# A two-layer attention and mixture kernel: softmax tiles transposed in 32 x 32 blocks by VectorE and completed by a trip through DRAM, instead of by identity products on TensorE

## The diff under test

`turn` and `keep_turned` are gone. VectorE transposes a tile of probabilities in 32 x 32 blocks (`turn_probs`, 128 x 1024 in one instruction) into `turned`, which holds a pair of tiles. SyncE stores the pair in DRAM (`store_probs`, 1 MB) and loads it back in four transfers of 32 partitions (`load_probs`), which brings the blocks to their partitions; `weigh` reads `probT`, of which there is now one buffer. The columns of a pair now stand in blocks of 64, and ScalarE and VectorE put them back in order when they move the context to `ctxT`. The orders of calls of all five engines in the loop over steps are new, and the loop begins at -5 and ends at N0 + 5. `scale_outputs` and `outputs` can now serve tiles whose left half ScalarE scales, but with all eight tiles in `LEFT_BY_DVE` the division of that work is as before. In the order of SyncE the loads of weights and queries stand between the transfers of probabilities. The diff, with the orders cut to one stretch of TensorE's and one of VectorE's:

```diff
+LEFT_BY_DVE = (0, 1, 2, 3, 4, 5, 6, 7)
+LOADS = 4
+def by_tile(half):
+    return half.rearrange("p (t a j) -> p a t j", t=2, a=4)
+def by_block(ps):
+    return ps[:, 0:2 * P].rearrange("p (a t j) -> p a t j", a=4, t=2)
...
-        probT = [m.sbuf(f"probT{k}", [P, TPB, 2 * P]) for k in range(2)]
+        probT, turned = m.sbuf("probT", [P, 4, TPB, 64]), m.sbuf("turned", [P, 4, TPB, 2, 32])
...
+        probs_dram = [nc.dram_tensor(f"probs_dram{k}", (P, 4, 512), F32, kind="Internal").ap() for k in range(2)]
...
-                def turn(n, t, h):
-                    if n not in steps:
-                        return
-                    pe.wait_ge(probs_made, 2 * (TPB * n + t) + h + 1)
-                    ps = claim(ring, ("probT", n, t, h), probT_kept, 16 * n + 2 * t + h + 1)
-                    for c in range(4):
-                        last = pe.transpose(ps[:, c * P:(c + 1) * P],
-                                            prob[t % 2][:, (4 * h + c) * P:(4 * h + c + 1) * P], ident[:, :])
-                    last.then_inc(probs_turned, 1)
-
                 def weigh(n, g):
...
-                    pe.wait_ge(probT_kept, 16 * n + 4 * g + 4)
+                    pe.wait_ge(probs_moved, 16 * LOADS * (4 * n + g + 1))
                     ps = claim(ring, ("ctx", n, g), ctx_ready, 4 * n + g + 1)
                     for k in range(TPB):
-                        last = pe.matmul(ps[:, 0:2 * P], vs[n % 2][:, k, :], probT[g % 2][:, k, :],
+                        last = pe.matmul(ps[:, 0:2 * P], vs[n % 2][:, k, :], probT[:, :, k, :],
                                          start=(k == 0), stop=(k == TPB - 1))
...
+                def store_probs(n, g):
...
+                    k = 4 * n + g
+                    sp.wait_ge(probs_turned, 2 * k + 2)
+                    if k >= 2:
+                        sp.wait_ge(probs_moved, 16 * LOADS * (k - 1))
+                    sp.dma_start(probs_dram[k % 2].rearrange("p b q -> p (b q)"),
+                                 turned[:, :, :, :, :].rearrange("p b k t j -> p (b k t j)")).then_inc(probs_stored, 16)
+
+                def load_probs(n, g):
...
+                    sp.wait_ge(probs_stored, 16 * (k + 1))
+                    if k:
+                        sp.wait_ge(ctx_made, k)
+                    for b in range(4):
+                        sp.dma_start(probT[32 * b:32 * b + 32, :, :, :].rearrange("r a k q -> r a (k q)"),
+                                     probs_dram[k % 2].rearrange("(a r) b q -> b r a q", a=4)[b]).then_inc(probs_moved, 16)
...
                 def softmax(n, t, c):
...
                     if k >= 2:
-                        act.wait_ge(probs_turned, 2 * (k - 2) + c + 1)
+                        act.wait_ge(probs_turned, k - 1)
...
-                def keep_turned(n, t, h):
-                    if n not in steps:
-                        return
-                    g = 4 * n + t // 2
-                    act.wait_ge(probs_turned, 16 * n + 2 * t + h + 1)
-                    if g >= 2:
-                        act.wait_ge(ctx_made, g - 1)
-                    act.activation(probT[g % 2][:, 4 * h:4 * h + 4, (t % 2) * P:(t % 2 + 1) * P],
-                                   ring.home["probT", n, t, h][:, :].rearrange("p (c q) -> p c q", c=4),
-                                   ACT.Copy).then_inc(probT_kept, 1)
...
+                def turn_probs(n, t):
...
+                    v.wait_ge(probs_made, 2 * k + 2)
+                    if t % 2 == 0 and k:
+                        v.wait_ge(probs_stored, 16 * (k // 2))
+                    v.transpose(turned[:, :, :, t % 2, :].rearrange("p b k j -> p k b j"),
+                                prob[t % 2][:, :].rearrange("p (k b r) -> p k b r", k=TPB, b=4))\
+                        .then_inc(probs_turned, 1)
...
-                for i in range(-3, N0 + 3):
+                for i in range(-5, N0 + 5):
...
                     scores(i - 1, 4, 0)
-                    turn(i - 1, 3, 1)
+                    values(i, 4, 1)
                     scores(i - 1, 4, 1)
                     scores(i - 1, 5, 0)
-                    batch_work(i - 2, 1)
                     scores(i - 1, 5, 1)
                     weigh(i - 1, 0)
+                    make_y(i, 0)
+                    scores_by_key(i - 1, 4)
                     sum_by_key(i - 1, 3)
...
                     gate_values(i + 2, 3, 1)
-                    lower_y(i + 2, 0)
+                    turn_probs(i + 1, 2)
+                    turn_probs(i + 1, 3)
                     find_largest(i + 1, 4, 0)
+                    find_largest(i + 1, 4, 1)
+                    find_largest(i + 1, 5, 0)
+                    find_largest(i + 1, 5, 1)
+                    join_largest(i + 1, 4)
```

More of the change, by code:

```diff
@@ L1 @@
 from contextlib import ExitStack
+from itertools import product
 import math
@@ L93, in idle_products, with gated_left, scaled @@
         pe.matmul(ps[:, 0:P], ident[:, :], ident[:, :], start=True, stop=True)
+def gated_left(n, t):
+    return len(LEFT_BY_DVE) * n + sum(u <= t for u in LEFT_BY_DVE)
+def scaled(n, t, c):
+    return 2 * (TPB * n + t) + c + 1 - gated_left(n, t)
 def both(pair, cols=slice(None)):
@@ L293, in peak_scores @@
                     b = n // HS
-                    if t == 0 and hh == 0 and c == 0:
+                    if t == 0:
                         pe.wait_ge(q_split, n + 1)
                         pe.wait_ge(ks_ready, 2 * (b + 1))
[L297 to L301, removed]
+                    for hh, c in product(range(2), range(2)):
+                        ps = claim(ring, ("peaks", n, t, hh, c), peaks_taken, 32 * n + 4 * t + 2 * hh + c + 1)
+                        rows = slice(64 * hh + 32 * c, 64 * hh + 32 * c + 32)
+                        pe.matmul(ps[:, :], qs[n % 2][rows, t * P:(t + 1) * P].bitcast(F32R),
+                                  ks_of[b % 2][rows, c * 512:(c + 1) * 512].bitcast(F32R),
+                                  start=True, stop=True).then_inc(peaks_made, 1)
                 def values(n, t, c):
@@ L367, in scores_by_key @@
                     b = n // HS
[L368 to L374, removed]
+                    if k == 0:
+                        pe.wait_ge(q_shifted, 2 * n + 2)
+                    for hh, c in product(range(2), range(2)):
+                        ps = claim(ring, ("scT", n, k, hh, c), exps_made, 32 * n + 4 * k + 2 * hh + c + 1)
+                        rows = slice(64 * hh + 32 * c, 64 * hh + 32 * c + 32)
+                        pe.matmul(ps[:, :], ks_of[b % 2][rows, k * P:(k + 1) * P].bitcast(F32R),
+                                  qs[n % 2][rows, c * 512:(c + 1) * 512].bitcast(F32R), start=True, stop=True)\
+                            .then_inc(scT_made, 1)
                 def sum_by_key(n, k):
@@ L501, in _ @@
                 qk_products()
-                for i in range(-3, N0 + 3):
+                for i in range(-5, N0 + 5):
+                    peak_scores(i, 1)
+                    sum_by_key(i - 1, 0)
+                    outputs(i - 2, 5, 0)
+                    scores_by_key(i - 1, 1)
+                    values(i, 2, 0)
+                    values(i, 2, 1)
+                    peak_scores(i, 2)
+                    sum_by_key(i - 1, 1)
+                    scores_by_key(i - 1, 2)
+                    outputs(i - 2, 5, 1)
+                    outputs(i - 2, 6, 0)
+                    peak_scores(i, 3)
+                    sum_by_key(i - 1, 2)
+                    peak_scores(i, 4)
+                    outputs(i - 2, 6, 1)
+                    outputs(i - 2, 7, 0)
+                    outputs(i - 2, 7, 1)
+                    batch_work(i - 2, 1)
@@ L571, in _ @@
                     scores(i, 1, 0)
                     scores(i, 1, 1)
+                    weigh(i - 1, 2)
                     turn_peaks(i, 0)
+                    turn_peaks(i, 1)
+                    outputs(i - 1, 1, 1)
+                    values(i + 1, 0, 0)
+                    values(i + 1, 0, 1)
                     outputs(i - 1, 2, 0)
+                    scores(i, 2, 0)
+                    scores(i, 2, 1)
                     outputs(i - 1, 2, 1)
-                    turn_peaks(i, 1)
@@ L600, in _ @@
                     scores(i, 3, 1)
+                    make_y(i, 1)
+                    values(i + 1, 1, 1)
                     outputs(i - 1, 4, 0)
[L602 to L609, removed]
@@ L681, in store_queries, with load_queries @@
                         sp.dma_start(q_dram[b % 2][:, rows, q * 512:(q + 1) * 512], kf[:, :]).then_inc(q_stored, 16)
-                def load_queries(n):
-                    if n not in steps:
+                def load_queries(n, first=False):
+                    if n not in steps or n == 0 and not first:
                         return
@@ L693, in load_queries, with load_values @@
                             sp.dma_start(qf[rows, :], q_dram[n // HS % 2][2 * h + hh, :, :]).then_inc(q_loaded, 16)
-                def load_values(n):
```

(130 more changed lines are left out.)

285 lines of the change are left out of this document (91 added, 194 removed).

## The program it belongs to

```python
# x: (4, 1024, 128), H = E = 8, P = 128
gate_v, gate_o = _get_sel_gate(x, sel_v_w, rs), _get_sel_gate(x, sel_o_w, rs)   # top 2 of 8 per head
q = einsum('bsd,hpd->bhsp', x, q_w); k = einsum('bsd,hpd->bhsp', x, k_w)
xv = einsum('bsd,hedp->bshep', x, v_w)
v = einsum('bshep,bshe->bhsp', xv, gate_v)
att = softmax(einsum('bhqp,bhkp->bhqk', q, k) * SCALE, axis=-1)                 # 1024 x 1024 per head
ctx = einsum('bhqk,bhkp->bqhp', att, v)
out = einsum('bshep,hepd->bsd', ctx[:, :, :, None, :] * gate_o[..., None], o_w)
```

## The kernel as it stood

| what | value |
|---|---|
| time, median of 3 runs | 3137.17 us (3132.07 to 3143.18) |
| span of the profiled execution | 3102.4 us |
| TensorE busy (products) | 2958.3 us, 95% |
| VectorE busy | 2183.4 us, 70% |
| ScalarE busy | 1926.7 us, 62% |
| GpSimd busy | 1838.9 us, 59% |
| DMA traffic | 124.71 MB, mean 40 GB/s |
| mean granted TensorE clock | 0.979 |

### One profiled run, no edit

One profiled execution on the slowest core, in us unless ns is written; L12 is line 12 of the kernel. 1 busy time (PEld: TensorE's weight loads), 2 busy tenths in 40 slices (PEclk: granted clock), 3 DMA queues, 4 the chain that ended last, 5 costly groups with the idle time before them and its releaser, 6 DMA issues. The chain is left out here.

```text
span 3102.4 us, 53399 instructions
## 1 busy us (share of the span) xinstructions
PE 2958.3 (95%) x17672; PEld 2071.1 (67%) x17672; DVE 2183.4 (70%) x4152; ACT 1926.7 (62%) x4366; POOL 1838.9 (59%) x2333
## 2 busy tenths in 40 slices
PE   4999999999999999999999999999999987899998
PEld 2666666666666666666666666666667675567675
DVE  7777888877778888777788887777777655235243
ACT  1576666676667666666666666666666743353634
POOL 2466666676666666676766676666666645433330
PEclk7899999999999999999999999999999989899999
DMA  5000001100100011001000110011001011233222
GB/s 171 21 22 23 22 22 33 32 23 26 44 26 22 23 32 33 23 23 37 29 22 22 33 32 23 23 37 29 23 22 40 16 42 44 65 96 104 86 77 87
DMA packets 140048, 124.71 MB, mean 40 GB/s; under 512 B 28662, under 2 KB 122304, under 8 KB 139680
## 3 DMA queue, kind: packets, MB, share of 16 engines
q1 hardware_dynamic: 127312, 88.75, 10.2%
q0 software_dynamic: 10160, 30.17, 3.1%
q10 hardware_dynamic: 2304, 2.36, 0.4%
HBM read 97.47 MB, written 29.28 MB: 41 GB/s over the span
## 5 line engine op out<-in xcount | busy, mean ns | idle before, releaser
L1340 DVE TENSOR_REDUCE m_peaks<-m_ring 128x1 f32<-128x512 f32 x1024 | 636.7, 681 | 95.3 <-PE m_ring L299 95.1
L1072 ACT ACTIVATE m_expA<-m_ring 128x512 f32<-128x512 f32 x1024 | 536.3, 607 | 120.5 <-PE m_ring L372 102.3
L933 POOL TENSOR_TENSOR m_vprod<-m_vprod 128x512 f32<-128x512 f32 x256 | 334.3, 1306 | 451.5 <-DVE m_vprod L1353 327.1
L1043 ACT ACTIVATE m_prob<-m_ring,m_negs 128x512 f32<-128x512 f32 x512 | 350.8, 691 | 285.9 <-DVE m_negs L1388 285.4
L943 POOL TENSOR_TENSOR m_oprod<-m_oprod 128x512 f32<-128x512 f32 x256 | 329.4, 1287 | 258.9 <-ACT m_oprod L1012 255.2
L350 PE MATMUL m_ring<-m_probT,m_vs 128*128 128x256 f32 x2048 | 464.4, 380 | 5.8 <-DVE m_vprod L1353 5.2
L350 PEld LDWEIGHTS m_ring<-m_probT,m_vs 128*128 128x128 f32 x2048 | 386.3, 190 | 68.4 <-issue 13.3
L1378 DVE TENSOR_REDUCE m_negs<-m_ring 128x1 f32<-128x512 f32 x512 | 344.3, 684 | 115.3 <-PE m_ring L105 113.2
L1353 DVE TENSOR_TENSOR m_vprod<-m_ring,m_gate 128x512 f32<-128x512 f32 x512 | 342.2, 687 | 112.4 <-PE m_ring L105 99.5
L1053 ACT ACTIVATE m_probT<-m_ring 128x512 f32<-128x512 f32 x512 | 294.0, 610 | 63.2 <-PE m_ring L338 61.8
L1012 ACT ACTIVATE m_oprod<-m_ring,m_go 128x128 f32<-128x128 f32 x1024 | 292.0, 372 | 34.6 <-PE m_ring L105 23.7
(11 more groups left out here) (322 smaller groups left out, 5558.3 us busy)
## 6 DMA issues: line engine op xcount, KB each, us to landing
m_wraw<-in_v_w SPq DMA_DIRECT2D x32, 512.0 KB, 4.1
m_qf<-q_dram SPq DMA_DIRECT2D x128, 128.0 KB, 2.7
m_wraw<-in_o_w SPq DMA_DIRECT2D x32, 512.0 KB, 4.3
q_dram<-m_kf SPq DMA_DIRECT2D x24, 256.0 KB, 4.4
listed<-in_pad SPq DMA_DIRECT2D x6, 897.0 KB, 11.5
m_xg<-listed SPq DMA_DIRECT2D x39, 138.0 KB
m_rows<-answers SPq DMA_DIRECT2D x8, 512.0 KB, 4.1
sums_dram<-m_sumsT ACTq DMA_DIRECT2D x128, 18.0 KB
```

What stands on the lines that cost most here:

```text
L933: vchain(pool.tensor_tensor(vprod[:, 0:512], vprod[:, 0:512], vprod[:, 512:1024], ALU.add))
L1043: act.activation(prob[t % 2][:, c * 512:(c + 1) * 512], ring.home["scores", n, t, c][:, :], ACT.Exp, bias=neg[t % 2], accum_out=den[n % 2] ...
L1072: act.activation(expA[hh][:, c * 512:(c + 1) * 512], ring.home["scT", n, k, hh, c][:, :], ACT.Exp)\
L1340: v.tensor_reduce(peaks[:, t, hh, c:c + 1], ring.home["peaks", n, t, hh, c][:, :], AX.X, ALU.max)\
```

## Forecast, written ahead of the run

TensorE bounded the kernel before; VectorE, at 66.2 us a step plus 2.5 us of waits, would bound it after. 3137 - 122 + 10 gave about 3025 us, put at 3018 for possibly shorter waits; range 2950 to 3110.

## Measured

Run time stayed within half a per cent, down by 0.25%.

| | time, median of 20 runs | lowest to highest |
|---|---|---|
| before | 3136.67 us | 3132.07 to 3151.51 |
| changed | 3129.03 us | 3117.70 to 3140.84 |

The ratio is 0.9975 (95% interval 0.9963 to 0.9986): 8 us less, where 119 us less had been forecast. About a fifteenth of the expected gain arrived.

A forecast was written before the change was run, and what follows sets the result against it.

The forecast's parts named there:

- off the path: DRAM store and loads of a pair: 12 to 15 us, within the pair's 17 us; perhaps 10 us when the pipeline drains.
- The estimate of 1.15 us: VectorE's transpose of 128x1024, eight a step: 1.15 us each, adding 9.2 us a step.
- the limit: VectorE in the step loop: busy time rises from 57.0 to 66.2 us a step, above TensorE's 63.3.
- 9.1 us a step off TensorE: Identity products removed from TensorE: 70.2 us of the eight-step stretch plus 2.5 us idling before them.
- TensorE's remaining 63.3 us: TensorE's own work per step once the identity products are gone: about 63.3 us.
- VectorE as the limit, with its waits: VectorE's 66.2 us plus some 2.5 us of waits from trading PSUM tiles with TensorE: a 68.7 us step.
- 3.8 us a step: Net saving in the step loop, to 68.7 us a step; over 32 steps 122 us.
- The strongest way to the other side: Single probT and turned buffers chain store, loads and product to 19 us: 76 us steps, 3250 us; chance of slower 0.11.

## Review

### Why the prediction was wrong

The forecast was 3018 us, in a range from 2950 to 3110 us; the kernel took 3129 us, and 3137 us before. The direction was right, and the gain forecast was 15 times too large.

**The main cause.** The passage through DRAM was counted at 10 us, and it costs 117 us. With the store and the loads left out, and the product reading the blocks where VectorE leaves them, the changed kernel took 3011 us; with all of them kept and their bytes cut to a quarter, 3013 us. So the places of the waits do not cost, the size of the transfers does, 138 GB/s where there were 29: the largest part by making the reload of another tile late, the next by holes on TensorE where a batch begins.

**The step that failed.** The step that failed put the passage "off the path", at 10 us in all, because 1 MB out and 1 MB back in 12 to 15 us fit within the 17 us of a pair; only its own consumer was looked at. For the probabilities this was nearly right: a store took 3.9 us to land and the four loads 7.0 to 7.4 us together, 11 us, and of a step's four products with the values only the last one found its operand no earlier than it came to it, and started 0.4 us late on average. What was not asked is what else is in flight then. Each step reloads a 512 KB query tile of the other attention from DRAM, as soon as its one buffer is free, and ScalarE, VectorE and TensorE all go on from it. In the changed kernel that reload is issued right behind the four loads of the last pair, 1 MB, the first of which went out less than 2 us earlier. It lands in 5.7 us where it took 2.6 to 2.7 us without the passage; ScalarE's copy of it starts 2.5 us later than with a quarter of the traffic, VectorE, which had not waited there before, waits 2.1 us a step for that copy, and an undisturbed step, one with no time at the lower clock in it, is 2.8 us longer than without the passage. Over 31 steps that is 87 us. With only the last pair's load cut to a quarter, one tenth of the traffic, the tile landed in 2.6 us again, an undisturbed step fell from 73.8 to 71.8 us, and the kernel took 3058 us: 71 of the 117 us hang on this one neighbourhood. The other 0.8 us of an undisturbed step was not traced.

**The queue is not the reason.** Issuing the tile from ScalarE's queue, and not behind the probabilities in SyncE's, left its landing at 5.8 us and the undisturbed step at 73.9 us (5.7 and 73.8 us in SyncE's). The Trainium skill says the same in "DMA: Bandwidth & Descriptors", section "Issuing engines are not separate DMA queues": transfers from any engine run on the same 16 DMA engines and interleave, so that another issuer saves only issue time. The trace agrees.

**The other losses of the passage.** Where a batch begins, SyncE issues 33 small transfers before the next pair's store, which so goes out some 10 us after the pair is turned, and TensorE stands still for 7.6, 5.6 and 7.6 us in front of the product with the values. These three steps take 251 us together, and 220 us without the passage; less the 2.8 us that each loses anyway, this is 23 us. More time falls at the lower clock as well: 82 us at 1.2 GHz within the loop, against 10 us before and 27 us without the passage. Such a stretch begins within 5 us of the start of each of the three holes; what the others follow was not shown, for there were 44 us both with the tile late and issued from ScalarE's queue and with the tile in time. What the clock adds beyond the holes was not isolated; 87 and 23 us leave 4 of the 114 us by which the loop is longer than without the passage.

**The transposes.** The estimate of 1.15 us for 128x1024 was good: they take 1.22 us. The Trainium skill, in "VectorE: DVE Perf Modes", section "The TRN2 errata — SBUF-src ops pay a fixed extra latency per instruction", gives (N + 151) / 0.96 ns for a float32 addition of N elements, an estimate of 1.224 us for 1024 if it holds for a transpose; the trace agrees with 1.221 us. But VectorE did not become the limit while the probabilities went through DRAM: transposes of an eighth of the size, which take 7.4 us a step off it, gave back 1.3 us of an undisturbed step and 18 us of the kernel (3111 us). The kernel with full transposes and no passage, 3011 us, stands 32 us above the kernel before with its products and copies simply left out, 2980 us, so transposes and new orders together cost that much.

**The gain from the products.** The prediction took 9.1 us a step off TensorE and held TensorE's remaining 63.3 us (its own numbers give 63.4) to be its need. Both were read wrongly. The stretch of 580 us holds 7.6 steps and not eight, as 488 identity products at 64 a step show, so a step took 76.1 us and not 72.5 us, and VectorE's busy time was 59.8 us a step and not 57.0. And the busy times of groups of matmuls overlap one another, so that a group's busy time divided by its count (0.144 us for an identity product) is not what one of it takes of TensorE (0.106 us from its start to the next product's start): with the products and ScalarE's copies of them left out and nothing in their place, a step fell by 5.4 us, from 76.11 to 70.76 us, at a TensorE that still showed 570 of 580 us busy. That is 156 us for the kernel.

**Luck in the forecast.** Without the passage the kernel lands within 7 us of the 3018 us forecast, by errors that offset each other in part. The products were to give 9.1 us a step and gave 5.4 us; VectorE as the limit, with its waits, was to take 5.4 us of that back, and transposes and new orders took 0.2 us. So the forecast saved 3.8 us a step and 122 us in the loop, where 5.1 us an undisturbed step came off and the loop fell by 140 us; of this 125 us reached the kernel's time, and the difference was not traced.

**The rival.** The strongest way to the other side was a chain of store, loads and product longer than a quarter of a step, 76 us a step and 3250 us. It named the right part, the passage, but the wrong mechanism: store, loads and product take 14.5 to 15 us together (3.9, 7.0 to 7.4 and 3.6 us), less than a quarter of a step, and away from the beginning of a batch the steps lose most of their time at the query tile. But for some tenths of a us at the last pair, the passage itself is what TensorE waits for in the three holes alone.

### What to carry to other kernels

Before work is moved to the DMA engines because "the transfer fits in the time that its consumer leaves", list the small transfers that are already there and sit on a path of their own, above all reloads of a single buffer issued the moment it is free, and ask whether they will share their moment with a megabyte; 0.75 MB less at that one place was worth more than half of what 6 MB cost. A mean share of 51% of the DMA engines was no comfort here, since what counted was what was in flight at the moment of the critical transfer. If one engine issues both bulk and small transfers in a fixed order, ask too how long the bulk then waits for its turn: here 10 us behind 33 small ones. And the worth of an operation on a busy TensorE is best measured by leaving it out: its busy time overlapped with its neighbours', 9.2 us a step by the group's row and 5.4 us when left out.

### What the runs showed of the hardware

- Four 128 KB loads issued less than 2 us behind four of 256 KB landed in 5.7 us, at a mean DMA share of 51%, and in 2.6 us when those in front carried 64 KB each. From another issuing engine's queue they landed in 5.8 us.
- A transpose of 128x1024 float32 in 32 x 32 blocks took VectorE 1.22 us, one of 128x128 took 0.29 us.
- TensorE at 96% busy in the windows view still had 5% to give: 558 us busy of 580 in the changed kernel, 569 us with no passage, but 2737 and 2872 instructions in them. The rate of instructions says more than the busy share.
- An identity product of 128x128 on float32 was followed by the next product's start after 0.106 us on average, while its own record was 0.277 us long.
- Traffic of 138 GB/s did not slow VectorE's arithmetic: its reductions took 678 ns with it and 680 ns without it, its transposes 1221 and 1222 ns.
